# Three expert pairs in whole float32 against one, with the second and third split earlier and the other half's statistics later

## The diff under test

The routing weights, the products and their precision by parts stay; the number of pairs in whole float32 goes from 3 to 1. The second pair (number 1) is split by ScalarE and GpSimd, the third (number 2) wholly by VectorE behind the routing, the fifth's low part goes from VectorE to GpSimd. The statistics of the other tokens are taken by VectorE after pair 1's hidden values, their power (`rr`) by GpSimd after its second `weigh`, z at pair 5, and the attention steps stand one or two pairs later. The load of the other tokens is issued after the weights of pairs 2 and 3.

```diff
--- before.py
+++ after.py
@@ -21,13 +21,14 @@
 H_RING = 10
 AHEAD = 3
 LAG = 4
-WHOLE = 3
-DVE_LO = (3, 4)
+WHOLE = 1
+DVE_HI = (2,)
+DVE_LO = (2, 3)
 EARLY = 3
 LONE_LOADS = 8
 WARM_UP, WARM_MID, WARM_END = 40, 3, 6
 
-Z, GRAM, BIAS, KEYS, SCORES, MIX, FOLD, Z_T, OUT = 3, 5, 7, 9, 10, 14, 15, 16, 18
+Z, GRAM, BIAS, KEYS, SCORES, MIX, FOLD, Z_T, OUT = 5, 7, 8, 10, 11, 15, 16, 17, 19
 BIAS_LOAD = 11
 
 
@@ -122,7 +123,7 @@
         s_wfirst = [sem(f"s_wfirst{i}") for i in range(2)]
         s_wload = [sem(f"s_wload{i}") for i in range(PAIRS)]
         s_wdown = [sem(f"s_wdown{i}") for i in range(2)]
-        s_whi, s_wlo_dve, s_wlo_pool = sem("s_whi"), sem("s_wlo_dve"), sem("s_wlo_pool")
+        s_whi, s_whi_dve, s_wlo_dve, s_wlo_pool = sem("s_whi"), sem("s_whi_dve"), sem("s_wlo_dve"), sem("s_wlo_pool")
         s_warm, s_ident, s_dve, s_pool = sem("s_warm"), sem("s_ident"), sem("s_dve"), sem("s_pool")
         s_ones, s_wide0 = sem("s_ones"), sem("s_wide0")
         s_var, s_rstd, s_vv, s_rr, s_zs, s_ln = sem("s_var"), sem("s_rstd"), sem("s_vv"), sem("s_rr"), sem("s_zs"), sem("s_ln")
@@ -156,7 +157,8 @@
             return buf[:, slot, a:b, :, :].rearrange("p k b m -> p (k b m)")
 
         def split_lo(eng, c):
-            eng.wait_ge(s_whi, c - WHOLE + 1)
+            own = c in DVE_HI
+            eng.wait_ge(s_whi_dve if own else s_whi, sum((k in DVE_HI) == own for k in range(WHOLE, c + 1)))
             wait_w_slot(eng, c)
             eng.tensor_tensor(flat(w_lo, c % W_RING, 0, 2), flat(stage, c, 0, 2),
                               flat(w_hi, c % W_RING, 0, 2).bitcast(F32), ALU.subtract
@@ -188,9 +190,9 @@
             for k in range(2):
                 sp.dma_start(flat(stage, 0, k, k + 1), w_all[:, 0, 2 * k * P:2 * (k + 1) * P]).then_inc(s_wfirst[k], 16)
             load_gate_up(1)
-            sp.dma_start(x_sb[:, CH:LT, :], x[:, CH:LT, :]).then_inc(s_xother, 16)
             load_gate_up(2)
             load_gate_up(3)
+            sp.dma_start(x_sb[:, CH:LT, :], x[:, CH:LT, :]).then_inc(s_xother, 16)
             load_gate_up(4)
             load_gate_up(5)
             load_downs(0)
@@ -381,6 +383,7 @@
             nc.scalar.preload_act_table(ACT.Exp)
             act.wait_ge(s_xnT, CH)
             nc.scalar.copy(x2[:, 0, :], xnT[:, :]).then_inc(s_xhi, 1)
+            split_hi(1)
             act.wait_ge(s_lmax, 1)
             nc.scalar.activation(ex[:, :, :], ex[:, :, :], ACT.Exp).then_inc(s_lexp, 1)
             nc.scalar.preload_act_table(ACT.Silu)
@@ -446,11 +449,13 @@
             nc.gpsimd.tensor_tensor(rstd[:, :], ve[:, :], mhalf[:, 0:CH], ALU.pow).then_inc(s_rstd, 1)
             pool.wait_ge(s_xhi, 1)
             nc.gpsimd.tensor_tensor(x2[:, 1, :], xnT[:, :], x2[:, 0, :].bitcast(F32), ALU.subtract).then_inc(s_xlo, 1)
-            pool.wait_ge(s_vv, 1)
-            nc.gpsimd.tensor_tensor(rr[:, :], vv[:, :], mhalf[:, :], ALU.pow).then_inc(s_rr, 1)
+            split_lo(pool, 1)
+            split_lo(pool, 4)
             weigh(0)
             split_lo(pool, 5)
             weigh(1)
+            pool.wait_ge(s_vv, 1)
+            nc.gpsimd.tensor_tensor(rr[:, :], vv[:, :], mhalf[:, :], ALU.pow).then_inc(s_rr, 1)
             split_lo(pool, 6)
             weigh(2)
             for c in range(7, PAIRS):
@@ -535,11 +540,9 @@
                 dve.wait_ge(s_xpose, k + 1)
                 nc.vector.tensor_copy(xnT[:, half(k)], x_ps[k]).then_inc(s_xnT, 1)
             routing()
-            dve.wait_ge(s_xother, 16)
-            ln_stats(range(CH, LT))
-
-            nc.vector.tensor_scalar(vv[:, :], mv[:, :, 1], 1.0 + LN_EPS, LN_EPS * LN_EPS, ALU.mult, ALU.add
-                                    ).then_inc(s_vv, 1)
+            dve.wait_ge(s_wload[2], 16)
+            nc.vector.tensor_copy(flat(w_hi, 2, 0, 2), flat(stage, 2, 0, 2)).then_inc(s_whi_dve, 1)
+            split_lo(dve, 2)
             for n in range(PAIRS):
                 if n >= EARLY:
                     routed(n)
@@ -551,6 +554,12 @@
                 if n < EARLY:
                     spread(n)
                 if n == 1:
+                    dve.wait_ge(s_xother, 16)
+                    ln_stats(range(CH, LT))
+
+                    nc.vector.tensor_scalar(vv[:, :], mv[:, :, 1], 1.0 + LN_EPS, LN_EPS * LN_EPS, ALU.mult, ALU.add
+                                            ).then_inc(s_vv, 1)
+                if n == 4:
                     dve.wait_ge(s_rr, 1)
                     nc.vector.scalar_tensor_tensor(out=z_shift[:, :], in0=mv[:, :, 0], scalar=-1.0, in1=rr[:, :],
                                                    op0=ALU.mult, op1=ALU.mult).then_inc(s_zs, 1)
```

## The program it belongs to

```python
xn = _layernorm(x)
s = _L0_attn_ref(xn, ...)      # softmax over channels (a 128x128 Gram matrix), plus xn
# _L0_ffn_ref(xn):
logits = x @ router_w.T
topk_vals, topk_idx = jax.lax.top_k(logits, 8)
topk_w = softmax(topk_vals)
dense_w = zeros((T, 16)).at[arange(T)[:, None], topk_idx].add(topk_w)
g = einsum('th,efh->etf', x, gate_w)
u = einsum('th,efh->etf', x, up_w)
h = silu(g) * u
out_e = einsum('etf,ehf->eth', h, down_w)
out = einsum('te,eth->th', dense_w, out_e)
x = x + s * silu(out)
```

## The kernel as it stood

| what | value |
|---|---|
| median of 3 executions | 78.28 us (78.21 to 78.84) |
| the profiled execution | 78.03 us, span 76.0 us on its slowest core |
| spans of cores 0 to 3 | 67.7 to 68.6 us, granted clock 0.996 to 1.0 |
| spans of cores 4 to 7 | 75.4 to 76.0 us, granted clock 0.834 to 0.841 |
| PE busy, slowest core | 71.1 us, 94% |
| DVE, ACT, POOL busy | 44.4, 32.6, 29.3 us |
| chain that ended last | PE 87%, DMA 3%, DVE 3% |
| one `split_lo` on POOL, mean of 17 | 1311 ns |
| slowest core: gate of pair 5 starts | 17.61 us |
| slowest core: Gram matmuls start, take | 20.35 us, 1.24 us |
| slowest core: gate of pair 6 starts | 21.32 us |

### One profiled run, no edit

How to read it: one execution, slowest core, us unless ns; L and a number is a source line. 1 busy time by engine, 2 the same in 40 slices (tenths; PEclk the granted TensorE clock), 3 DMA queues, 4 the chain that set the end, 5 groups by cost and what they waited for, 6 DMA issues and landing times.

```text
span 76.0 us, 1238 instructions; the slowest of 8 cores (67.7 to 76.0 us)
## 1 busy us (share of the span) xinstructions
PE 71.1 (94%) x427; PEld 64.7 (85%) x427; DVE 44.4 (58%) x125; ACT 32.6 (43%) x60; POOL 29.3 (39%) x32
## 2 busy tenths in 40 slices
PE   4989999999999999999999999999999999999910
PEld 4978888997999999979899999999899899988700
DVE  0253899999938466484653398574754943660040
ACT  1502699489163706505089953454355033020020
POOL 5031236976949162361524093093623600000000
PEclk9999998888888888888888888888888888888885
DMA  0869999999998999999500000000000000000002
GB/s 6 147 137 288 304 296 281 310 316 312 217 52 216 354 340 322 294 280 338 208 12 0 0 0 0 0 4 9 0 0 0 0 0 0 0 0 0 0 0 69
DMA packets 5525, 9.71 MB, mean 128 GB/s; under 512 B 656, under 2 KB 2704, under 8 KB 5520
## 3 DMA queue, kind: packets, MB, share of 16 engines
q1 hardware_dynamic: 5232, 9.57, 44.1%
q10 hardware_dynamic: 288, 0.07, 0.4%
HBM read 9.51 MB, written 0.13 MB: 127 GB/s over the span
## 4 chain that ended last, share of the span: by engine, by line
PE 87%; DMA 3%; DVE 3%; POOL 1%; issue 1%; ACT 1%; DVEq 0%
PE psum L260 30%; PE psum L214 15%; PE psum L216 13%; PE psum L215 13%; PE psum L224 7%; DMA x_sb<-x 3%; PE psum L307 1%; POOL rstd L446 1%; PE psum L279 1%; PE psum L271 1%; PE psum L334 1%; PE psum L286 1%; DVE stats L471 1%; PE psum L321 1%; DVE yT L588 1%
## 5 line engine op out<-in xcount | busy, mean ns | idle before, releaser
L161 POOL TENSOR_TENSOR w_lo<-stage,w_hi 128x512 fp32r<-128x512 f32 x17 | 22.2, 1311 | 22.2 <-ACT w_hi L372 22.2
L260 PE MATMUL psum<-h,stage 128*128 128x256 f32 x88 | 26.2, 436 | 0.0
L214 PE MATMUL psum<-x,w_hi 128*128 128x256 f32 x76 | 26.2, 344 | 0.0
L483 DVE TENSOR_TENSOR h<-psum,route 128x512 f32<-128x512 f32 x19 | 13.1, 690 | 18.0 <-ACT psum L376 17.9
L216 PE MATMUL psum<-x,w_lo 128*128 128x256 f32 x76 | 23.1, 304 | 0.0
L215 PE MATMUL psum<-x,w_hi 128*128 128x256 f32 x76 | 23.1, 304 | 0.0
L376 ACT ACTIVATE psum<-psum 128x512 f32<-128x512 f32 x19 | 11.1, 582 | 22.4 <-PE psum L216 22.2
L260 PEld LDWEIGHTS psum<-h,stage 128*128 128x128 f32 x88 | 17.9, 222 | 2.1
L214 PEld LDWEIGHTS psum<-x,w_hi 128*128 128x128 f32 x76 | 16.7, 220 | 1.2 <-issue 0.7
L215 PEld LDWEIGHTS psum<-x,w_hi 128*128 128x128 f32 x76 | 16.8, 221 | 0.4
L216 PEld LDWEIGHTS psum<-x,w_lo 128*128 128x128 f32 x76 | 16.7, 220 | 0.0
(11 more groups left out here) (90 smaller groups left out, 43.5 us busy)
## 6 DMA issues: line engine op xcount, KB each, us to landing
stage<-w_all SPq DMA_DIRECT2D x14, 384.0 KB, 16.1
stage<-w_all SPq DMA_DIRECT2D x7, 256.0 KB, 6.7
stage<-w_all SPq DMA_DIRECT2D x2, 512.0 KB, 9.3
col_sb<-columns SPq DMA_DIRECT2D x1, 322.0 KB, 9.2
stage<-w_all SPq DMA_DIRECT2D x2, 128.0 KB, 4.4
x_sb<-x SPq DMA_DIRECT2D x1, 128.0 KB, 5.4
bqk_bc<-bias_row SPq DMA_DIRECT2D x1, 128.0 KB, 14.4
xT_sb<-xT SPq DMA_DIRECT2D x1, 128.0 KB, 16.0
```

Source lines behind the costliest of these rows:

```text
L161: eng.tensor_tensor(flat(w_lo, c % W_RING, 0, 2), flat(stage, c, 0, 2), flat(w_hi, c % W_RING, 0, 2).bitcast(F32), ALU.subtract).then_inc( ...
L214: nc.tensor.matmul(dst, hi, pair[:, 0, :], start=True, stop=False)
L260: last = nc.tensor.matmul(ffn_ps, stage[:, m, 2, b, :], h[:, m % H_RING, b * T:(b + 1) * T], start=(m == 0 and b == 0), stop=(m == PAIRS - ...
L483: nc.vector.tensor_tensor(h[:, n % H_RING, :].rearrange("p (b t) -> p b t", b=2), gate_ps[n % GATE_RING].rearrange("p (b t) -> p b t", b=2 ...
```

## Expected

TensorE on the slower-clocked cores was taken to set the end. Its saving of 0.7 us in the first pairs would be spent on GpSimd and VectorE, a net centred near zero: 78.3 us, range 77.5 to 79.1.

## Timing with the edit

Faster: a run takes 9.5% less time than it did.

| | before | after |
|---|---|---|
| median | 78.29 us (78.21 to 78.84, 4 executions) | 70.97 us (70.74 to 71.18, 4 executions) |
| ratio | 1 | 0.905 (95% interval 0.900 to 0.910) |
| profiled execution, slowest core | 78.03 us, span 76.0 us | 70.98 us, span 69.1 us |
| cores below a granted clock of 0.9 | 4 of 8 in the profiled execution | none in any of the 4 |
| PE busy, slowest core | 71.1 us | 63.2 us |

The change is 7.3 us faster, outside the range of the prediction. The view by cores of the kernel after says where the time came from.

What follows compares the result with a forecast made beforehand.

Steps and rivals of the forecast that it cites:

- on the slower-clocked cores: At the kernel's end: TensorE on these cores sets it, so how early it gets through the first pairs counts.
- the whole sum: Over the kernel: 0.7 us saved on TensorE, spent again by GpSimd and VectorE; net centred near zero, 78.3 us.
- The chances: For the kernel's time: 0.22 faster by over 1%, 0.54 within 1%, 0.24 slower by over 1%.
- the second wait: Ahead of pair 2: VectorE's own split ends at about 11.9 instead of 11.1 us, and pair 2 begins there.
- 0.7 us of saved TensorE work: In the opening: splitting pairs 1 and 2 removes at most about 0.2 + 0.5 us, 0.9 at the higher clock.
- a net of 0.4 us either way: Over the kernel: between a gain of 0.4 and a loss of 0.4 us, once the 0.7 saved is spent.
- VectorE held behind GpSimd: In the routing: a VectorE operation with both inputs in SBUF waits for GpSimd's, until 9.4 us; unheld, 77.6 us.
- the one that the prediction named: In the routing: the VectorE step that began at 8.47 us would be held until 9.4 us.
- The GpSimd queue: Ahead of pair 6: its low part ends at 20.7 us; slipping another 0.8 us would give 79.2 us.

## Looking back

### Why the prediction was wrong

**The step that failed is its first: that TensorE "on the slower-clocked cores" sets the end.** It took their clock as a given, and the whole sum stands on it. The lower clock was no property of those cores. In 35 further executions of the kernel before, four to eight cores had it, and which ones differed from one to the next. It came from the kernel's own opening, in which TensorE worked without a break from the router to beyond 11 us, and the change took it away: granted clock 0.84 to 1.0 on the slow cores, 7.3 us at the end. The chances were spread over a schedule of half a microsecond either way, and a change of the clock was not among the ways considered, though the profile before had cores at 68 us and at 76 us with the same program side by side.

**The main cause of the measured outcome is the pause of TensorE in the opening, not the cheaper products and not the moved steps.** With a wait of 0.55 us for the routing put between pairs 0 and 1 of the kernel before, and nothing else changed, all cores kept the clock and undisturbed executions took 71.44 and 71.57 us, against 78.3. With the two pauses of the kernel after filled by 0.8 us of products that nothing reads, nine of ten executions took 77.8 to 78.7 us. On another chip, with only the first pause filled, 77.95 us, and cores low in all ten executions; with only the second filled, 77.7 to 77.9 us in three of four and 70.73 us in the fourth. So the first pause matters most, and the second seems to help. With all moved steps but no pair split, 78.28 us. With two whole pairs in place of one, and so no wait for GpSimd, 77.61 us.

**Nothing was meant to pause.** Splitting pair 1 makes TensorE wait for GpSimd's low part (0.57 us on core 6, the slowest before), and splitting pair 2 makes it wait for VectorE's (0.28 us on core 0). The prediction saw only the second wait, and booked it as a loss. It had no first one: it let GpSimd's low part of pair 1 start at 8.10 us, when GpSimd's own queue was free, and end at 9.4 us, just when TensorE is through pair 0. It started at 8.39 us, as ScalarE's high part, held by its weights to 7.69 us, was done only at 8.31 us, and ended at 9.66 us. This wait, which the sum put at nothing, was the gain.

**At an unchanged clock the sum came out on three cores of four.** It forecast that 0.7 us of saved TensorE work, 0.9 at the higher clock, would be taken back by the other engines, for a net of 0.4 us either way. On cores 0 to 2, at full clock in both traces, the last down products start 0.04 to 0.20 us later than before; on core 3, which waits 0.76 us for GpSimd's low part of pair 1, they start 0.93 us later, outside that net. GpSimd took back what core 0 had gained: its gate of pair 5 starts at 17.40 us in place of 17.76, but pairs 6 and 7 start at 19.88 and 22.38 us, right behind their low parts, which end at 19.82 and about 22.3 us.

**VectorE held behind GpSimd: right in kind.** The prediction had the routing held until GpSimd's low part of pair 1 ended, at 9.4 us. On core 6 that operation ran from 8.39 to 9.66 us, and a masking step of the routing, 0.19 us long before, took 1.16 us and ended at 9.71 us. It was the step after the one that the prediction named. Before:

```profile
8.70 0.19 DVE L515 TENSOR_TENSOR ex<-ex,lr 128x32 f32<-128x32 f32 x1
```

The Trainium skill, page "SBUF — State Buffer", section "Who interferes with whom", says that a VectorE instruction with two SBUF inputs contends with a GpSimd instruction that reads SBUF; this trace agrees, with that 1.16 against 0.19 us. Pair 2 was forecast at 11.9 us and began at 11.68.

**The GpSimd queue: too pessimistic.** The low part of pair 6 was put at an end of 20.7 us and ended at 19.94. TensorE began pair 6 at 20.00 us, so the wait was there, but 0.7 us earlier than forecast. The six pieces from the low part of pair 4 on took 7.3 us, without a gap between them (rr 1.02 us, as forecast); by an estimate from that, the forecast of 20.7 us lets the queue begin at 13.4 us. The low part of pair 4 started at 12.63 us, while VectorE was still at that of pair 3 (12.14 to 12.82 us), and took 1.35 us, hardly more than the mean of 1.30 us.

### What to carry to other kernels

When cores that run the same program show two clocks, the clock is a variable of the sum and not a constant: ask of each change what it does to TensorE's unbroken stretch ahead of the fall (here from 7.4 to 11.1 us). Here a wait of half a microsecond between the first two pairs was worth about twelve times its length; the cheapest test is to put one wait into the kernel before, and look at the clock of every core in several executions. Filling the pauses of the opening lost 10%.

### What the runs showed that was not expected

- The clock falls for cores in twos (0 and 1, 2 and 3, 4 and 5, 6 and 7), not for a die (cores 0 to 3 or 4 to 7) as a whole: in every execution on record the cores below 0.9 come in these pairs. With the second pause filled, cores 0, 1, 6 and 7 were at 0.84 and cores 2 to 5 at 1.0 in the same execution. The Trainium skill, page "TensorE: Matmul & The Clock Gate", Part 1, says the whole die; here the measurement decides. Whether the load of the other cores counts for a pair's clock was not tried.
- The kernel before had at least four cores low in each of 35 further executions, so its 78.3 us is steady although no single core is always low.
- What holds the clock is not sharp. In the kernel before, cores 0 to 3 of the profiled execution had no pause in the opening either and kept 1.0; with both pauses filled, one execution in ten had no core below 0.9. The margin of the kernel after is not known: its four executions had no core low, with first pauses from under 0.3 to 1.0 us and a second of about 0.3 us on most cores. Why a pause acts so, how long it must be, and whether it must come before the fall, was not tried.
- One core ran its opening at half speed, and the cause is open. In the execution of 73.86 us of the kernel with the pause alone, core 3's whole matmuls took up to 774 ns in place of about 388 ns, the speed of 1.2 GHz in place of 2.4 GHz, for about 5 us; its span was 71.8 us against 69. The granted clock column shows 1.00 there, so that column doesn't show this. Core 3 had waited 0.68 us for the normalised tokens ahead of its transposes, but that wait alone isn't the cause: cores 1 and 6 of the same execution waited 0.95 and 0.92 us there, and their whole matmuls weren't slow.
